# Two products of the first cross attention from split words, a paired linear mix, and one sum for the last expert

**Trace summary.** How to read it: one execution, slowest core, us unless ns; L and a number is a source line. 1 busy time by engine, 2 the same in 40 slices (tenths; PEclk the granted TensorE clock), 3 DMA queues, 4 the chain that set the end, 5 groups by cost and what they waited for, 6 DMA issues and landing times.

```text
span 220.4 us, 5063 instructions; the slowest of 8 cores (219.0 to 220.5 us)
## 1 busy us (share of the span) xinstructions
PE 209.2 (95%) x2101; PEld 173.9 (79%) x2101; DVE 132.5 (60%) x323; ACT 115.7 (52%) x271; POOL 11.1 (5%) x21
## 2 busy tenths in 40 slices
PE   6599999999999999999989999989999999999993
PEld 5485876867988698777779888866798988898882
DVE  3378899587340459676565336644656876577651
ACT  3133997343406450132317267747389976687640
POOL 6003041000000000000200000000000000000000
PEclk9999999999999999999999888888888888888888
DMA  6999999974007754569999974000329999100000
GB/s 111 300 321 336 295 340 339 329 232 142 23 0 288 217 202 149 193 235 280 320 324 363 351 205 178 3 0 0 135 71 303 296 306 345 80 0 3 0 0 21
DMA packets 7301, 42.08 MB, mean 191 GB/s; under 512 B 936, under 2 KB 1536, under 8 KB 2928
## 3 DMA queue, kind: packets, MB, share of 16 engines
q1 hardware_dynamic: 6992, 41.30, 57.7%
q10 hardware_dynamic: 288, 0.48, 0.9%
HBM read 41.66 MB, written 0.11 MB: 190 GB/s over the span
## 4 chain that ended last, share of the span: by engine, by line
PE 78%; DMA 8%; DVE 7%; ACT 4%; SPq 1%; issue 1%; POOL 1%; DVEq 0%
PE bank L186 55%; PE bank L1234 8%; DMA ring<-w_wk 8%; PE bank L1235 4%; PE bank L1154 3%; PE bank L889 2%; ACT split L279 2%; PE bank L188 1%; PE bank L189 1%; PE bank L190 1%; SPq L220 1%; PE bank L847 1%; DVE X L663 1%; POOL prob L243 1%; DVE rs L569 1%
## 5 line engine op out<-in xcount | busy, mean ns | idle before, releaser
L186 PE MATMUL bank<-xT,ring 128*64 128x112 f32 x1008 | 55.8, 273 | 3.4 <-DMA ring<-w_qk 3.1
L186 PEld LDWEIGHTS bank<-xT,ring 128*64 128x64 f32 x1008 | 52.6, 145 | 7.0 <-DMA ring<-w_qk 3.7
L1234 PE MATMUL bank<-split,qz 128*112 128x512 f32 x64 | 26.2, 444 | 0.0
L1235 PE MATMUL bank<-split,hl 128*112 128x256 f32 x64 | 19.3, 302 | 0.0
L471 ACT ACTIVATE hT<-bank,cb_sb 128x112 f32<-128x112 f32 x64 | 17.2, 350 | 0.6 <-PE bank L186 0.5
L186 PE MATMUL bank<-ring,hT 128*64 128x256 f32 (+2 forms) x120 | 17.0, 389 | 0.1
L796 DVE TENSOR_TENSOR hl<-hT,qz 128x448 fp32r<-128x448 f32 x16 | 10.0, 625 | 11.6 <-ACT qz L477 11.6
L1234 PEld LDWEIGHTS bank<-split,qz 128*112 128x112 f32 x64 | 12.9, 201 | 4.5 <-DVE split L789 0.7
L889 PE MATMUL bank<-ident 128*128 128x128 f32 x84 | 13.3, 313 | 1.6 <-POOL ident L232 1.6
L889 PEld LDWEIGHTS bank<-ident 128*128 128x128 f32 x84 | 12.2, 224 | 2.9 <-POOL ident L232 1.6
L754 DVE CUSTOM_DVE_ANT_0 p<-bank,mask_sb 112x375 f32<-112x375 f32 x16 | 8.7, 546 | 8.7 <-PE bank L186 8.5
(11 more groups left out here) (220 smaller groups left out, 357.7 us busy)
## 6 DMA issues: line engine op xcount, KB each, us to landing
ring<-w_e SPq DMA_DIRECT2D x10, 1024.0 KB, 7.7
late<-w_e SPq DMA_DIRECT2D x6, 1024.0 KB, 12.4
ring<-w_gu SPq DMA_DIRECT2D x4, 1024.0 KB, 6.9
ring<-w_f SPq DMA_DIRECT2D x3, 1024.0 KB, 6.5
ring<-w_wq SPq DMA_DIRECT2D x2, 1024.0 KB, 13.6
ring<-w_w SPq DMA_DIRECT2D x2, 1024.0 KB, 18.7
ring<-w_dn SPq DMA_DIRECT2D x4, 512.0 KB, 5.1
ring<-w_qk SPq DMA_DIRECT2D x2, 512.0 KB, 8.1
```

The lines of the kernel that those rows point to most:

```text
L186: return nc.tensor.matmul(o, left, right, start=start, stop=stop)
L1234: nc.tensor.matmul(at[0:T, :].rearrange("p (w d) -> p w d", w=2), hh[:, e % 2, f, :], both, start=f == 0, stop=False)
L1235: ins = nc.tensor.matmul(at[0:T, D:2 * D], hl[:, e % 2, f, :], both[:, 0, :], start=False, stop=f == FT - 1)
```

**Starting point.**

| | before |
|---|---|
| time, median of 2 | 223.81 us |
| profiled execution: its time, its span | 222.46 us, 220.4 us |
| spans of the 8 cores | 219.0 to 220.5 us |
| TensorE busy | 209.2 us (95%) |
| VectorE busy | 132.5 us (60%) |
| ScalarE busy | 115.7 us (52%) |
| GpSimd busy | 11.1 us (5%) |
| chain that ended last, by engine | PE 78%, DMA 8%, DVE 7%, ACT 4% |

**Computes.**

```python
# first cross attention, 16 heads of 64; context 375 x 256
q, k, v = xn @ wq, cn @ wk, cn @ wv            # wq, wk, wv: 256 x 1024
qn, kn = l2norm(q), l2norm(k)                  # per head
out = (qn @ kn.T) @ v                          # per head; the kernel does qn @ (kn.T @ v)
x = Q + out @ wo + bo                          # wo: 1024 x 256
...
# linear attention, 16 heads of 16
W = cumsum(einsum('bld,ble->blde', K, V)); out = einsum('bld,blde->ble', Q, W)
...
# last mixture, 8 experts, top 2
y = sum_e share[:, e] * (gelu(x @ W1[e] + b1[e]) @ W2[e] + b2[e])
```

**Patch.**

- Queries: `xT` and `wq` are split into high and low fp32r words, and the product is three fp32r matmuls for each f32 one. ScalarE makes the high words of `wq` and of half of `xT`, GpSimd the low words of `wq`, VectorE the other half's high words and both low words of `xT`. `context(11)` now stands before the queries. The words of `wq` take over the buffer of the words of `wk` once the keys are done, those of `xwo` the buffer of `wv`.
- Output product: the same with `oT` and `xwo`; the products with the high words of `oT` come first, those with the low words last. ScalarE copies both halves of the high words of `oT` (before, VectorE copied one half).
- X2's four small VectorE operations move from behind the norm to between the two copies of `kvd`.
- `wq` and `xwo` give their slots back when their low words are made; `e1_0` waits for the output product.
- Linear mix: heads' groups 0 and 1, then 3 and 2, are issued in turns, each group to its own 32 partitions of the result.
- Last expert: its three products are accumulated in one place of 256 columns, and one VectorE operation adds it to X in place of two.

```diff
+                def x_w_lo(name):                                   # GpSimd
+                    for half in range(2):
+                        pool.wait_ge(s(f"x_{name}_hi"), half + 1)
+                        hi, lo = x_pair(name, half * INNER, INNER)
+                        nc.gpsimd.tensor_tensor(lo, w(name, half * INNER, INNER), hi.bitcast(F32), ALU.subtract)...
+                x_w_lo("wq")
+                x_w_lo("xwo")
...
+                x_w_hi("wq", 0)                                     # ScalarE
                 ctx_keep(6)
+                x_w_hi("wq", 1)
                 ctx_keep(7)
...
                 ctx_keep(10)
+                ctx_keep(11)
+                x_w_hi("xwo", 0)
                 for n in range(2):
                     act.wait_ge(s("x_q"), n + 1)
                     A(qsq[:, 512 * n:512 * n + 512], ps[1 + n][0:T, :], ACT.Square)...
...
+                x_w_hi("xwo", 1)
...
-                act.wait_ge(s("x_o"), 1)
-                A(oT[:, 0:4, :], ps[0]..., ACT.Copy).then_inc(s("x_o_kept_a"), 1)
+                for n in range(2):
+                    act.wait_ge(s("x_o"), n + 1)
+                    A(oTw[0][:, 4 * n:4 * n + 4, :], ps[3 * n]..., ACT.Copy).then_inc(s("x_o_hi"), 1)
...
-                dve.wait_ge(s("x_o"), 2)                            # VectorE
-                V.tensor_copy(oT[:, 4:8, :], ps[3]...).then_inc(s("x_o_kept_d"), 1)
+                for n in range(2):
+                    dve.wait_ge(s("x_o_hi"), n + 1)
+                    V.tensor_tensor(oTw[1][:, 4 * n:4 * n + 4, :], ps[3 * n]..., oTw[0]..., ALU.subtract).then_inc(s("x_o_lo"), 1)
...
-                    for part in range(2):
+                    for part in range(2 if e < E1 - 1 else 1):
...
-                        ins = mm(ps[1 + n][0:T, :], xT[:, k, :], w("wq", k * INNER + 512 * n, 512), k == 0, k == KT - 1)   # TensorE
+                            pe.wait_ge(s("x_xT_lo"), k + 1)
+                            pe.wait_ge(s("x_wq_lo"), k + 1)
+                        ins = mm(ps[1 + n][0:T, :], cut(xTw, slice(None), k), x_pair("wq", k * INNER + 512 * n, 512), k == 0, k == KT - 1)
...
-                    ins = by_tokens(ps[1][0:T, 0:D], oT, "xwo", tiles=range(4 * n, 4 * n + 4))
+                    for f in range(4 * n, 4 * n + 4):
+                        for part in range(2):
+                            mm(ps[1][0:T, 0:D], oTw[0][:, f, :], x_pair("xwo", f * D, D)[part], f + part == 0, False)
+                for n in range(2):
+                    pe.wait_ge(s("x_o_lo"), n + 1)
+                    for f in range(4 * n, 4 * n + 4):
+                        ins = mm(ps[1][0:T, 0:D], oTw[1][:, f, :], x_pair("xwo", f * D, D)[0], False, f == FT - 1)
...
-                for r, masked, n in ((0, "d_masked", 1), (1, "d_masked", 2), (3, "d_masked_p", 1), (2, "d_masked", 3)):
+                for two, masked, n in (((0, 1), "d_masked", 2), ((3, 2), "d_masked", 3)):
                     pe.wait_ge(s(masked), n)
-                    for k in range(KT):
-                        for e in range(2):
+                    for k, e, r in itertools.product(range(KT), range(2), two):
...
+                            for n in range(2):                      # the last expert alone
+                                nc.tensor.matmul(at[0:T, 0:D], hh[:, e % 2, f, :], both[:, n, :], start=f + n == 0, stop=False)
+                            ins = nc.tensor.matmul(at[0:T, 0:D], hl[:, e % 2, f, :], both[:, 0, :], start=False, stop=f == FT - 1)
```

More of the change, by code:

```diff
@@ L1 @@
+import itertools
 from contextlib import ExitStack
@@ L47 @@
     "qk0": ("a_qk", 2), "qk1": ("a_qk", 2), "qk2": ("a_qk", 4), "v": ("a_v", 2), "ao": ("a_y", 1),
-    "wq": ("x_q", 2), "xwo": ("x_y", 1), "w1": ("m_h", 2), "w2": ("m_y", 1), "qv1": ("d_v", 1), "wq1": ("e_q", 2),
+    "wq": ("x_wq_lo", 2), "xwo": ("x_xwo_lo", 2), "w1": ("m_h", 2), "w2": ("m_y", 1), "qv1": ("d_v", 1), "wq1": ("e_q", 2),
     "f0": ("e_h", 2), "f1": ("e_h", 4), "f2": ("e_w2", 1), "wo1": ("e_y", 1),
@@ L148, in build_program @@
             esb = lambda name, shape, dt=F32: early.enter_context(nc.sbuf_tensor(name, shape, dt))
-            ctx, cT0 = esb("ctx_sb", [P, CH, D]), esb("cT0", [P, KT, S2])
+            cT0 = esb("cT0", [P, KT, S2])
             cTs = (esb("cTs_hi", [P, KT, S2], F32R), esb("cTs_lo", [P, KT, S2], F32R))
-            vA, probT = esb("vA", [T, INNER]), esb("probT", [T, 4, 4, T])
+            vA = esb("vA", [T, INNER])
             kn, vx, ksq, kvd = esb("kn", [CP, CH, INNER]), esb("vx", [CP, CH, INNER]), esb("ksq", [CP, CH, INNER]), esb("kvd", [P, HP, P])
+            with ExitStack() as first:
+                fsb = lambda name, shape, dt=F32: first.enter_context(nc.sbuf_tensor(name, shape, dt))
+                ctx, probT = fsb("ctx_sb", [P, CH, D]), fsb("probT", [T, 4, 4, T])
+            xTw = (esb("xT_hi", [P, KT, T], F32R), esb("xT_lo", [P, KT, T], F32R))
+            oTw = (esb("oT_hi", [P, HP, T], F32R), esb("oT_lo", [P, HP, T], F32R))
         qz1 = sb("qz1", [P, H, T], F32R)
@@ L176, in pair, with x_pair @@
             x = split[SPLIT.index(name)]
+            return x[:, a:a + n], x[:, 2 * INNER + a:2 * INNER + a + n]
+        def x_pair(name, a, n):
+            x = split[("wq", "xwo").index(name)]
             return x[:, a:a + n], x[:, 2 * INNER + a:2 * INNER + a + n]
@@ L215, in _ @@
                     if name == "e1_0":
-                        sp.wait_ge(s("x_o"), 2)
+                        sp.wait_ge(s("x_y"), 1)
                     for old in before[name]:
@@ L245, in _ @@
                 pool.wait_ge(s("a_norm"), 4)
+                def x_w_lo(name):
+                    for half in range(2):
+                        pool.wait_ge(s(f"x_{name}_hi"), half + 1)
+                        hi, lo = x_pair(name, half * INNER, INNER)
+                        nc.gpsimd.tensor_tensor(lo, w(name, half * INNER, INNER), hi.bitcast(F32), ALU.subtract).then_inc(s(f"x_{name}_lo"), 1)
+                x_w_lo("wq")
+                x_w_lo("xwo")
                 pool.wait_ge(s("x_turned"), 2)
@@ L329, in _, with x_w_hi @@
                     a_keep_pT(2 * i - 7)
+                def x_w_hi(name, half):
+                    act.wait_ge(*loaded(name))
+                    act.wait_ge(s("ctx_ready"), {"wq": 6, "xwo": 12}[name])
+                    A(x_pair(name, half * INNER, INNER)[0], w(name, half * INNER, INNER), ACT.Copy).then_inc(s(f"x_{name}_hi"), 1)
+                x_w_hi("wq", 0)
                 ctx_keep(6)
+                x_w_hi("wq", 1)
                 ctx_keep(7)
@@ L339, in _ @@
                 ln_second_half(LN_B, LN_BANKS[LN_B][1], LN1)
+                act.wait_ge(s("ln_half1"), LN_B + 1)
+                A(xTw[0][:, 1, :], xT[:, 1, :], ACT.Copy).then_inc(s("x_xT_hi1"), 1)
                 ctx_keep(10)
+                ctx_keep(11)
+                x_w_hi("xwo", 0)
                 for n in range(2):
@@ L343, in _ @@
                     A(qsq[:, 512 * n:512 * n + 512], ps[1 + n][0:T, :], ACT.Square).then_inc(s("x_squared"), 1)
-                    if n == 0:
-                        ctx_keep(11)
                 act.wait_ge(s("x_summed"), 1)
                 A(qss[:, 0:H], qss[:, 0:H], ACT.Sqrt).then_inc(s("x_rooted"), 1)
+                x_w_hi("xwo", 1)
                 act.wait_ge(s("cleared"), 4)
@@ L360, in _ @@
                 x_keep_kv(1)
-                act.wait_ge(s("x_o"), 1)
-                A(oT[:, 0:4, :], ps[0][:, 0:4 * T].rearrange("p (a b) -> p a b", b=T), ACT.Copy).then_inc(s("x_o_kept_a"), 1)
+                for n in range(2):
+                    act.wait_ge(s("x_o"), n + 1)
+                    A(oTw[0][:, 4 * n:4 * n + 4, :], ps[3 * n][:, 0:4 * T].rearrange("p (a b) -> p a b", b=T), ACT.Copy).then_inc(s("x_o_hi"), 1)
                 ln_sqrt(LN_M)
@@ L608, in _ @@
                 ln_first_half(LN_B, LN1)
[L609 to L613, removed]
+                dve.wait_ge(s("ln_half0"), LN_B + 1)
+                V.tensor_copy(xTw[0][:, 0, :], xT[:, 0, :]).then_inc(s("x_xT_hi0"), 1)
+                for k in range(KT):
+                    dve.wait_ge(s(f"x_xT_hi{k}"), 1)
+                    V.tensor_tensor(xTw[1][:, k, :], xT[:, k, :], xTw[0][:, k, :].bitcast(F32), ALU.subtract).then_inc(s("x_xT_lo"), 1)
                 dve.wait_ge(s("ctx_kept"), 6)
@@ L629, in _ @@
                 for n in range(2):
+                    if n == 1:
+                        dve.wait_ge(s("ln_inner"), 1)
+                        c.link(V.reciprocal(std[:, 0:1], std[:, 0:1]))
+                        c.link(V.tensor_scalar(X2[:, :], X[:, :], mv[:, 0:1], std[:, 0:1], ALU.subtract, ALU.mult))
+                        c.link(V.tensor_tensor(X2[:, :], X2[:, :], row("bo_x", D), ALU.add))
+                        c.link(V.tensor_tensor(X[:, :], X[:, :], row("b2_x", D), ALU.add))
                     dve.wait_ge(s("x_kv"), n + 1)
```

(39 more changed lines are left out.)

**Effect.** Faster: a run takes 1.4% less time than it did.

The changed kernel takes 220.54 us (median of 7 runs) against 223.74 us (6 runs) for the kernel before on the same chip: ratio 0.9855, 95% interval 0.9841 to 0.987. That is 3.2 us, 2.8 to 3.6 us by the interval. The profiled executions are 1.7 us apart (220.8 and 222.46 us), and the slowest cores' spans 1.5 us (219.0 and 220.5 us). Of the times in this document, medians are over all executions of a kernel, while ratios, mean spans and mean clocks leave out the executions in which one die fell more than 1% behind the other at a lower clock or that took over 1.5% longer than the quickest.

The account below looks back on a forecast made before the run. The prediction took TensorE, busy in 95% of the span, to bound the kernel; 0.6 + 0.6 + 0.4 + 0.5 = 2.1 us less gave 221.8 us, with a range of 220.2 to 223.6 us.

Parts of the forecast that it names:

- the sum of 2.1 us: All three places together: queries 0.6, output product 0.6, linear mix 0.4 and last expert 0.5 us less.
- TensorE bounds the kernel, so a shorter product shortens the end by its own length: All three places: TensorE, busy in 95% of the span, carries the chain; savings count fully unless a new wait precedes them.
- Queries: 0.6 us less: First cross attention's query halves: about 3.5 us become 2.8 us with twelve fp32r matmuls of 512 columns, 0.6 us less.
- Output product: 0.6 us less: First cross attention's output product: about 3.4 us become 2.8 us with 24 fp32r matmuls of 256 columns, 0.6 us less.
- No new wait above 0.3 us: Words for queries and output product: ready by 43 and 58 us, before use at 48 to 49 and 60 us.
- the estimated 2.6 us each: Low words on GpSimd: 1024 columns take about 2.6 us, scaled from 448 columns in 1.13 us.
- the strongest way to a slower kernel: GpSimd and VectorE slow each other; xwo's low words or divided queries come 2 to 3 us late, 225 us; no separate chance.
- Linear mix: 0.4 us: Linear mix: two groups overlap in turns, 2.18 us become 1.6 to 1.8, partly eaten by waiting for two masks; 0.4 us.
- Last expert: 0.5 us: Very end of the kernel: one of two closing additions goes, 0.48 us; the matmuls stream as many columns as before.

**Why the prediction was right, and what it missed.**

**The outcome and its cause.** The kernel became faster, 3.2 us measured (ratio 0.9855, interval 0.9841 to 0.987) where 2.1 us had been forecast, and 220.54 us lies in the forecast range of 220.2 to 223.6. The main cause is that the chain of work that ends last got shorter in three places: TensorE's products of the first cross attention, its linear mix, and one VectorE addition at the very end. With the whole change the mean span of a core shrank by 1.89 and 1.90 us on two chips whose clock stays near full. On one of them the cross attention's part alone gave 0.90 us and the linear mix and the last sum together 0.89 us, and the traces of the measured pair of kernels show 2.05 us. That is shown. What is not shown is the last 1.1 us of the 3.2, over a third of what was measured: the spans of the kernel before's timed executions on that chip were not recorded, its one recorded execution took 222.46 us, 1.0 us less than the quickest of its timed ones, and no part held an excess on the other chips. Part of it may lie ahead of the change: in that recorded execution the cores reached the self attention's output product after 39.3 us in the mean, against 39.7 us in the changed kernel's on that chip and 39.8 to 40.1 us in the five recorded on the two chips with a steady clock. So the 3.2 us do not confirm the sum of 2.1 us; the stretches and the two steady chips do.

**TensorE bounds the kernel, so a shorter product shortens the end by its own length.** Right for the chain as a whole: where the clock was steady the cross attention's part gave 0.90 us of the 0.93 us of its stretch, and the two small parts together 0.89 us of their 0.99. Each of these two alone was timed only where the clock falls in short stretches, and its ratio (0.9996 and 0.9989) could not be told from 1 there; how the 0.89 us divide rests on the traces.

**Queries: 0.6 us less.** Right: twelve fp32r matmuls of 512 columns took 2.80 us, and TensorE reached the next product 0.63 us earlier.

**Output product: 0.6 us less.** The product itself did it, 2.90 us in place of 3.45. The term as a whole was mis-sized: 0.24 us went back, as the product started later.

**No new wait above 0.3 us.** On the chain the bound held, with 0.24 us, but the reasoning behind it missed a step. It asked whether GpSimd's words would be ready in time, and they were: those of `wq` at 43.73 us, those of `xwo` at 57.87 us, at the estimated 2.6 us each (2.5 measured). It took the subtractions as otherwise free for VectorE. In the changed kernel one of four small VectorE operations, moved to where GpSimd subtracts, took 1.52 us in place of 0.41, and ended 0.61 us after GpSimd did. Behind it the second copy of `kvd` came 0.4 us late and the output product 0.24 us. With those four operations placed after the low words of `oT`, the operation took 0.42 us and the stretch lost 0.24 us more, and so did the mean span of the dies at a high clock. A contention of the two engines was named as the strongest way to a slower kernel, with 2 to 3 us, on the words of `xwo` or the divided queries. It came at a tenth of that size and in another place: neither of these two was late, a copy behind the slowed operation was.

**Linear mix: 0.4 us.** Right in mechanism, near in size: 2.18 us became 1.42 us, shorter than the 1.6 to 1.8 us expected, and waiting for two masks put its start 0.28 us later, which leaves 0.48 us.

**Last expert: 0.5 us.** Right: from the mix's result to the end it is 0.51 us less at full clock and 0.64 us less where the clock fell, 0.48 us of it the addition that is gone.

**The clock was left out.** The sum was taken as if the granted clock did not answer to the change. In the executions behind the ratios on the two steady chips it did not. On a third, where the clock falls to 0.81 in short stretches and rises again, the cross attention's part alone took 0.93 us out of its stretch, but the time only changed by a ratio of 0.9991 (0.9971 to 1.0011), at a mean clock of 0.934 in place of 0.941, while the two other parts kept the clock of before. That the denser products cause the lower clock is suggested by these ten executions and was not tried in another way. A count over all executions on the two steady chips points the same way: two or more cores had a mean granted clock below 0.96 in 9 of 15 with the cross attention's words against 1 of 11 without on one chip, and in 5 of 20 against 1 of 23 on the other. It was not planned as a test, so a cause is not shown. The Trainium skill, in "TensorE: Matmul & The Clock Gate", Part 1, tells of a peak-current limit that sets a whole die to 13/16 of the clock soon after a third of its cores starts dense matmuls and holds it there while the load lasts. The level fits, as the rows show 0.81. The rest does not fit these traces: with all eight cores at the same work the mean clock stayed at 0.995 or above in most executions on two chips, on a third it fell and rose again, and in one execution cores 6 and 7 fell to 0.81 at 117 us and stayed there while cores 4 and 5 of the same die kept 0.992 and 1.000. The measurements decide.

**What to carry to other kernels.**

Work handed to GpSimd is not free for VectorE: look at which VectorE instructions stand beside it, and put those that read and write SBUF elsewhere (here three of them took 0.78, 0.69 and 1.52 us in place of 0.42, 0.19 and 0.41) when a later one is waited for. Measure a stretch between two marks of the chain before believing a difference of spans; here it agreed between cores to 0.02 us, where whole spans differed by 2 us. A gain below 1% on eight cores should be timed on more than one chip, as the time kept nearly all of the chain's gain on two chips here and hardly any of it on a third.

**What the runs showed of the hardware that was not expected.**

- The same kernel took 223.7, 218.5, 210.2 and 210.0 us in four sets of executions, the last three on three different chips. The order goes with the granted clock: in the first it fell at about 118 us to 0.81 and stayed there (mean 0.91), in the second it fell in stretches (mean 0.941), in the other two it stayed at 0.995 or above. From the linear mix to the end, cores whose clock fell to 0.81 at 117 us took 107.2 us and the other cores of the same execution 94.0 us.
- fp32r matmuls of 256 columns follow each other by 0.12 us (24 in 2.90 us), half the 0.235 us of 512 columns, with a weight load for each.
- A VectorE operation of 0.41 us that began 0.91 us ahead of the end of a GpSimd subtraction took 1.52 us and ended 0.61 us behind it, while a copy out of a bank beside the same subtraction kept its 0.43 us.
- Two column groups of 32 fed in turns take 1.42 us for 32 instructions, 2.18 us when fed one group after the other.
